# Four stages of a graph-network kernel: ScalarE's order in two convolutions and a relational stage, and the order of stores in a weighting stage

## The chip, the cores and the metric

The kernel runs on one core of a Trainium2 chip. The time is device microseconds of that core, from the first to the last instruction of one execution, with a little launch time around it. The engines are TensorE (PE; PEld are its weight loads), VectorE (DVE), ScalarE (ACT), GpSimd (POOL, which here issues the indexed gathers) and SyncE (SP, which issues all other transfers). Each takes its own instructions in order, and semaphores tie them together.

## The reference

The input is x, 100000 nodes by 64 features, with 50000 edges sorted by destination. Four graph layers follow one another, each with a layer norm in front and its input added behind:

```python
h = relu(layernorm(x)); x = x + gcn(h)        # two graph convolutions:
#   conv: h' = h @ W; msg = h'[src] * dinv[src] * dinv[dst]; out = segment_sum(msg, dst) + b
h = relu(layernorm(x)); x = x + relational_attention(h)
#   msg = h[src] @ W_r[edge_type], weighted by softmax over a node's edges, summed by node,
#   + bias, layernorm * g + b, relu
h = relu(layernorm(x)); x = x + rgcn(h)       # two relational convolutions, batch norm between:
#   out = sum over r of mean(h[src] of type r) @ w[r]  +  h @ root + b
h = relu(layernorm(x)); x = x + edge_attention(h)
```

Where a node has no incoming edge, each layer's result there depends on its own row alone. The kernel computes those rows in the same loops as the edges.

## The kernel before

The program is a chain of stages, each ended by a barrier of all engines. A stage walks over the 50000 edges in 49 chunks of 128 partitions by 8 edges (T = 8), 64 features each, and, where nodes are handled, over 49 chunks of 128 by 16 nodes. A chunk's number is `c.index`, its parity `c.k`. Nearly every tile exists twice, once for each parity, so a chunk can reuse what the chunk two before it has freed. `ready(eng, sems, c)` waits until chunk c has been produced, `free(eng, sems, c)` until chunk c - 2 has been consumed. Nothing reorders work: the code of each engine is its queue.

The helpers set what stands in a row. `leading` on ACT and PE runs `first(c+1)`, then `second(c)`. `trailing` on ACT runs `first(c+1)`, `second(c)`, `third(c-1)`. `streamed` on SP runs `loads(c)`, `early(c-1)`, `late(c-4)`. `skewed` on DVE runs `front(c+1)`, `middle(c)`, `back(c+1)`, `finish(c-lag)`. The last instruction of a step raises the semaphore on which another engine waits.

The four stages that the change touches, with the prefix of their tiles in the profile:

- **First convolution (`ca`)**. POOL gathers rows `g`. DVE copies them out (`x`), centres them, and norms them to `h`. PE turns `h` (`t_ps`), ACT copies the turned rows (`ht`), PE multiplies by the weights (`m_ps`), ACT copies the products (`m`), DVE sums them along the edges (`s`, `sum_along`). Beside it PE brings `g` to `o_ps`, and ACT writes `kept`, that is `o_ps` times the 0/1 column `off` made by DVE. A second norm runs on `u` (`usq`, `uvar`, `usd`, `h_next`): squares and root on ACT, the rest on DVE.
- **Second convolution (`cb`)**. The same path without the first norm. SP also loads node rows `nx`, PE adds a constant row to them in `o_ps` (1024 columns a chunk), and ACT copies that to `ny`. DVE multiplies the running sums by `DINV_DST`, adds a bias and `target` (`y`), and norms `y` through `u`, `usq`, `uvar`, `usd` to `h_next`, which belongs to the chunk two before the one that ACT is at.
- **Weighting (`w1` in the code, `w` in the profile)**. SP loads `m` and `base`; DVE scales, sums (`s`), centres and norms (`y`) and writes `full`; SP stores `s` and `full`.
- **Second relational stage (`rb`)**. DVE adds gathered rows to `x`; ACT copies them doubled to `hs` (step `norm`); PE turns them (`ts_ps`); ACT reads the turned rows out to `hst` and makes `nht` from the loaded node rows `nz` (step `turn_out`); DVE cuts `hst` by relation (`by_rel`, semaphore `parted`); PE runs 64 products (`m_ps`), then for the chunk before 16 products of `nht` (`o_ps`, step `inactive`); ACT reads `m_ps` out to `m` (step `results`); DVE sums, and adds `o_ps` and `nx`. In `turn_out`, `free(act, n_made, c)` makes `nht` of chunk c wait for the `o_ps` products of chunk c - 2. PE's order is: turn chunk c + 1, products of c, `o_ps` products of c - 1.

Of the kernel before, what the change touches and what calls it, by code (L numbers as in the profile page):

```python
# [20 lines left out]
ALU = mybir.AluOpType  # L21
# [204 lines left out]
def build(nc, A, out):  # L226
# [33 lines left out]
    with top:  # L260
# [949 lines left out]
        def convolution(first):  # L1210
# [3 lines left out]
            with ctx:  # L1214
# [106 lines left out]
                def _(act):  # L1321
                    def norm(c):
                        if first:
                            squares(act, x[c.k][:, :, :], sq[c.k][:, :, :], centred, squared, c)
                            deviation(act, var[c.k][:, :], sd[c.k][:, :], summed, rooted, c)
                            squares(act, u[c.k][:, :, :], usq[c.k][:, :, :], ucentred, usquared, c)
# [4 lines left out]
                    def next_norm(c):  # L1331
                        squares(act, u[c.k][:, :, :], usq[c.k][:, :, :], ucentred, usquared, c)
                        next_root(c)

                    def product(c):
# [4 lines left out]

                        ready(act, m_made, c)
                        free(act, s_ready, c)
                        nc.scalar.activation(m[c.k][:, :, :], m_ps[c.k][:, :].rearrange("p (t d) -> p t d", d=D),
                                             ACT.Copy).then_inc(m_ready[c.k], 1)
                        if first:
# [8 lines left out]
                            next_root(c)  # L1354
                        else:
# [4 lines left out]
                            if not (isinstance(c.half, int) and c.half == 0):  # L1360
                                next_norm(at(c.half - 1, c.k))
# [45 lines left out]
                def _(dve):  # L1407
# [5 lines left out]
                    def front(c):  # L1413
                        ready(dve, gathered, c, 16 * T)
                        if first:
# [6 lines left out]
                            free(dve, kept_ready, c)  # L1422
                            dve.tensor_scalar(off[c.k][:, :], g[c.k][:, :, D + 1], 0.0, None,
                                              ALU.is_equal).then_inc(off_ready[c.k], 1)
# [51 lines left out]
                    def finish(c):  # L1476
# [39 lines left out]
        def carry(tag, raw, table=None, more=None, stats=False, base=None):  # L1516
# [3 lines left out]
            with ctx:  # L1520
# [53 lines left out]
                def _(dve):  # L1574
# [7 lines left out]
                    if more == "scaled":  # L1582

                        st.link(dve.scalar_tensor_tensor(lead[:, :], carried[:, :], slots[:, 0, DINV_DST, 0:1],
                                                         lead[:, :], ALU.mult, ALU.add))
                    else:
                        st.link(dve.tensor_tensor(lead[:, :], lead[:, :], carried[:, :], ALU.add))
# [392 lines left out]
        def weighted():  # L1980
            ctx = ExitStack()
            with ctx:
# [22 lines left out]
                def _(sp):  # L2005
# [10 lines left out]
                    def late(c):  # L2016
                        ready(sp, y_ready, c)
                        sp.dma_start(edge_cols(rows(x2), c), full[c.k][:, :, :]).then_inc(y_out[c.k], 16)
                    streamed(sp, CH, loads, early, late)
# [63 lines left out]
        def relational(first):  # L2083
            ctx = ExitStack()
            tag = "ra" if first else "rb"
            with ctx:
# [127 lines left out]
                def _(act):  # L2214
# [57 lines left out]
                    trailing(act, CH, norm, turn_out, results)  # L2272
# [674 lines left out]
```

## Time and profile before

| what | value |
|---|---|
| median of the runs shown | 6634.92 us (6623.7, 6634.92, 6676.22) |
| time of the profiled execution | 6672.99 us |
| its span, first to last instruction | 6671.3 us |
| TensorE's mean granted clock in it | 0.673 of full speed |
| busy share of the span | PE 55%, PEld 44%, DVE 71%, ACT 30%, POOL 48% |
| DMA traffic | 771.74 MB, mean 116 GB/s |

The stages follow one another, so the busy shares are means over stages with different limits. What a stage is worth is read in its own stretch of the trace. The four stages lie at about 912 to 1501 us (`ca`), 1513 to 2530 us (`cb`), 3380 to 3903 us (`w`) and 4807 to 5570 us (`rb`).

### The profile page before, as it was taken

How to read it: one execution, taken by the hardware profiler on the slowest of the kernel's cores; microseconds unless marked ns; L12 is line 12 of the kernel's file. 1: busy time of each engine (PE TensorE's matmuls, PEld its weight loads, DVE VectorE, ACT ScalarE, POOL GpSimd, SP SyncE). 2: the span in 40 equal slices, each digit the busy share in tenths (PEclk: the TensorE clock that was granted, in tenths of full speed). 3: DMA queues.
4: the chain of work that ended last, by engine and by line, in shares of the span. 5: the costliest groups of instructions: out<-in, count | busy, mean ns of one | idle time of the engine just before them, and what ended most of it. 6: DMA issues, size and time to landing. Idle time of an engine off the chain costs nothing. (4 is left out here: it accounts for less than half of the span.)

```text
span 6671.3 us, 83190 instructions
## 1 busy us (share of the span) xinstructions
PE 3701.0 (55%) x20524; PEld 2961.9 (44%) x20547; DVE 4719.6 (71%) x10001; ACT 1974.2 (30%) x4181; POOL 3187.8 (48%) x3171
## 2 busy tenths in 40 slices
PE   6425545543333345999800038888688985444443
PEld 3212222221111115999800037777488985444442
DVE  9868867774444445777777758888567776888886
ACT  0013323331111112444322223333233332444443
POOL 7424456655333324555200034444255554777776
PEclk8656655555555556888755559999777777666665
DMA  1136633324333333434223346666499995343342
GB/s 54 31 104 188 187 103 94 89 91 98 101 101 105 102 99 74 94 87 91 54 74 99 98 92 123 125 125 126 94 222 253 248 248 140 108 108 108 109 108 72
DMA packets 518233, 771.74 MB, mean 116 GB/s; under 512 B 191131, under 2 KB 210053, under 8 KB 518150
## 3 DMA queue, kind: packets, MB, share of 16 engines
q1 hardware_dynamic: 412430, 670.05, 29.6%
q0 software_dynamic: 101024, 99.79, 15.8%
q10 hardware_dynamic: 4696, 1.07, 0.1%
q14 instruction: 65, 0.53, 0.0%
q8 instruction: 18, 0.29, 0.0%
HBM read 426.51 MB, written 348.28 MB: 116 GB/s over the span
## 5 line engine op out<-in xcount | busy, mean ns | idle before, releaser
L811 POOL DMA_INDIRECT cb_g<-sum0a,last_i x392 | 389.8, 994 | 549.4 <-DVEq L1433 440.3
L811 POOL DMA_INDIRECT ra_g<-x,last_i x392 | 374.8, 956 | 422.2 <-DVEq L2367 312.4
L811 POOL DMA_INDIRECT rb_g<-sum2a,last_i x392 | 408.1, 1041 | 310.9 <-DVEq L2367 179.3
L811 POOL DMA_INDIRECT a_g<-h,last_i x392 | 385.9, 984 | 317.5 <-DVEq L1834 207.4
L1875 PE MATMUL rb_m_ps<-wrel,rb_by_rel 128*128 128x64 f32 x3136 | 486.3, 333 | 68.5 <-DVEq L2384 68.5
L1875 PEld LDWEIGHTS rb_m_ps<-wrel,rb_by_rel 128*128 128x128 f32 x3136 | 480.8, 248 | 75.5 <-DVEq L2384 75.5
L811 POOL DMA_INDIRECT ca_g<-x_info,src_i x392 | 389.4, 993 | 203.2 <-issue 115.0
L822 POOL DMA_INDIRECT out<-a_y,out_i x392 | 401.6, 1025 | 138.5 <-issue 118.6
L811 POOL DMA_INDIRECT a_g<-sum2b,last_i x392 | 395.3, 1008 | 119.5 <-issue 119.5
L1875 PE MATMUL a_m_ps<-wrel,a_by_rel 128*128 128x64 f32 x3136 | 418.6, 302 | 0.0
L1875 PEld LDWEIGHTS a_m_ps<-wrel,a_by_rel 128*128 128x128 f32 x3136 | 413.0, 218 | 0.0
L1381 PE MATMUL cb_t_ps<-ident,cb_h 128*128 128x128 f32 x196 | 54.6, 434 | 617.6 <-DVE cb_h L1437 617.6
L1875 PE MATMUL ra_m_ps<-wrel,ra_by_rel 128*128 128x64 f32 x3136 | 368.6, 280 | 0.0
L1875 PEld LDWEIGHTS ra_m_ps<-wrel,ra_by_rel 128*128 128x128 f32 x3136 | 367.2, 198 | 0.0
L2678 PE MATMUL a_t_ps<-ident,a_h 128*128 128x128 f32 x392 | 96.5, 427 | 478.0 <-DVEq L2786 478.0
L811 POOL DMA_INDIRECT nf_got<-in_x,idx_j x196 | 223.9, 1142 | 275.8 <-DMA xd<-nf_got 190.8
L1047 DVE TENSOR_REDUCE cb_uvar<-cb_usq 128x8 f32<-128x512 f32 x49 | 33.6, 686 | 428.9 <-ACT cb_usq L1043 428.9
L1381 PEld LDWEIGHTS cb_t_ps<-ident,cb_h 128*128 128x128 f32 x196 | 35.0, 217 | 644.7 <-DVE cb_h L1437 644.7
L1164 PE MATMUL nf_z_ps<-nf_ht,wblock 128*128 128x512 f32 x196 | 182.7, 1086 | 235.1 <-ACT nf_ht L1141 235.1
L816 POOL DMA_INDIRECT lead<-raw,lead_idx x1 | 1.0, 1006 | 652.3 <-DVE c_extra L1578 652.3
L1869 DVE SCALAR_TENSOR_TENSOR rb_by_rel<-rb_types,relid,rb_hst 128x1024 f32<-128x1024 bf16 x196 | 240.7, 1289 | 95.8 <-ACT rb_hst L2247 67.5
L389 PE MATMUL c_t_ps<-ident,turn 128*128 128x128 f32 x2 | 1.0, 476 | 550.8 <-DVEq L379 550.8
(622 smaller groups left out, 10956.5 us busy)
## 6 DMA issues: line engine op xcount, KB each, us to landing
x_info<-nf_x SPq DMA_DIRECT2D x48, 528.0 KB, 2.7
z_nodes<-nf_z SPq DMA_DIRECT2D x49, 512.0 KB, 3.0
rb_nz<-z_nodes SPq DMA_DIRECT2D x49, 512.0 KB, 13.2
nf_x<-in_x SPq DMA_DIRECT2D x48, 512.0 KB
cb_nx<-in_x SPq DMA_DIRECT2D x48, 512.0 KB
x_kept<-cb_ny SPq DMA_DIRECT2D x48, 512.0 KB, 3.7
rb_nx<-x_kept SPq DMA_DIRECT2D x48, 512.0 KB, 9.5
out<-rb_ny SPq DMA_DIRECT2D x48, 512.0 KB, 7.6
```

The source lines that it names most:

```text
L389: nc.tensor.transpose(result[:, 0:P], turn[:, :], ident[:, :]).then_inc(turned, 1)
L811: return pool.indirect_dma_start(out=tile, out_offset=None, in_=dram_t, in_offset=bass.IndirectOffsetOnAxis(ap=idx, axis=0))
L816: return pool.indirect_dma_start(out=tile, out_offset=None, in_=dram_t, in_offset=bass.IndirectOffsetOnAxis(ap=idx, axis=0), bounds_check= ...
L822: return pool.indirect_dma_start(out=dram_t, out_offset=bass.IndirectOffsetOnAxis(ap=idx, axis=0), in_=tile, in_offset=None, bounds_check= ...
L1047: dve.reduce_sum(var, sq, AX.X).then_inc(summed[c.k], 1)
L1164: last = nc.tensor.matmul(z_ps[c.k][:, j * 512:(j + 1) * 512], wblock[:, ROOT1, :], ht[c.k][:, j * 512:(j + 1) * 512], start=True, stop=True)
L1381: last = nc.tensor.transpose(t_ps[c.k][:, j * P:(j + 1) * P], h[c.k][:, 2 * j:2 * j + 2, :].rearrange("p t d -> p (t d)"), ident[:, :])
L1869: st.mark(dve.scalar_tensor_tensor(by_rel[:, rr, :], types[:, :], relid[:, rr:rr + 1], turned[:, :], ALU.is_equal, ALU.mult))
L1875: last = nc.tensor.matmul(m_ps[:, t * D:(t + 1) * D], by_rel[:, rr, t * P:(t + 1) * P], wrel[:, which, rr, :], start=(rr == 0), stop=(rr = ...
L2678: last = nc.tensor.transpose(t_ps[:, t * P:(t + 1) * P], h[c.k][:, t, :, :].rearrange("p a d -> p (a d)"), ident[:, :])
```

## The change

In `ca`, ACT's squares of `u` for a chunk move from its own `norm` step to behind the `usd` root of the chunk before, and DVE makes `off` after it has copied and centred `x`, from `cur` rather than from `g`. In `cb`, ACT's step `next_norm` (squares `usq`, root `usd`) moves from behind the `ny` copy to ahead of the `m` readout; that readout is cut into eight pieces that multiply by `DINV_DST` on the way, and DVE's multiplication by it goes away. As those pieces read `cur`, DVE's `front` now waits until `m` of chunk c - 2 has been read. What the sum carries from one partition to the next is now scaled too, so `carry` adds it unscaled. In the weighting, SP stores `full` of chunk c - 1 right after it has issued `base` of chunk c, and no longer in `late`. In `rb`, ACT runs `turn_out` of a chunk ahead of `norm` of the next.

```diff
                             squares(act, x[c.k][:, :, :], sq[c.k][:, :, :], centred, squared, c)
                             deviation(act, var[c.k][:, :], sd[c.k][:, :], summed, rooted, c)
-                            squares(act, u[c.k][:, :, :], usq[c.k][:, :, :], ucentred, usquared, c)
+                            if isinstance(c.index, int) and c.index == 0:
+                                next_squares(c)
...
+                        if not first and not (isinstance(c.half, int) and c.half == 0):
+                            next_norm(at(c.half - 1, c.k))
                         ready(act, m_made, c)
                         free(act, s_ready, c)
...
+                            for t in range(T):
+                                last = nc.scalar.activation(m[c.k][:, t, :], m_ps[c.k][:, t * D:(t + 1) * D], ACT.Copy,
+                                                            scale=cur[c.k][:, DINV_DST, t:t + 1])
...
                             next_root(c)
+                            if not (isinstance(c.index, int) and c.index == CH - 1):
+                                next_squares(at(c.half, c.k + 1))
...
-                            if not (isinstance(c.half, int) and c.half == 0):
-                                next_norm(at(c.half - 1, c.k))
...
                             centre(dve, st, x[c.k][:, :, :], mean[c.k][:, :], T, centred, c)
+                            free(dve, kept_ready, c)
+                            dve.tensor_scalar(off[c.k][:, :], cur[c.k][:, DINV_SRC, :], 0.0, None,
+                                              ALU.is_equal).then_inc(off_ready[c.k], 1)
                         else:
+                            free(dve, m_ready, c)
...
-                            st.link(dve.tensor_tensor(y[c.k][:, :, :], s[c.k][:, :, :], bc(fcur[:, DINV_DST, :], T),
-                                                      ALU.mult))
-                            st.link(dve.tensor_tensor(y[c.k][:, :, :], y[c.k][:, :, :], rb(B2_L0, T), ALU.add))
+                            st.link(dve.tensor_tensor(y[c.k][:, :, :], s[c.k][:, :, :], rb(B2_L0, T), ALU.add))
...
+                        if not (isinstance(c.index, int) and c.index == 0):
+                            store(prev(c))
...
+                        for k in range(1, 4):
+                            turn_out(at(0, k))
+                            norm(at(0, k + 1))
+                            results(at(0, k - 1))
+                        with act.Fori(2, pairs) as i:
+                            for k in range(2):
+                                turn_out(at(i, k))
+                                norm(at(i, k + 1))
+                                results(at(i, k - 1))
```

ACT in the loop of the second convolution, one chunk, before (`usq` and `usd` belong to the chunk two earlier):

```order
L1339 ACTIVATE cb_ht0<-cb_t_ps0 128x512
L1343 ACTIVATE cb_m0<-cb_m_ps0 128x512
L61 REGISTER_ALU
L1358 ACTIVATE cb_ny0<-cb_o_ps0 128x1024
L1043 ACTIVATE cb_usq0<-cb_u0 128x512
L1051 ACTIVATE cb_usd0<-cb_uvar0,eps 128x8
```

and the same chunk now:

```order
L1343 ACTIVATE cb_ht0<-cb_t_ps0 128x512
L1043 ACTIVATE cb_usq0<-cb_u0 128x512
L1051 ACTIVATE cb_usd0<-cb_uvar0,eps 128x8
L1354 ACTIVATE cb_m0<-cb_m_ps0,cb_cur0 128x64 x8
L61 REGISTER_ALU
L1372 ACTIVATE cb_ny0<-cb_o_ps0 128x1024
```

Squares and root now stand behind the copy of the turned rows, ahead of both readouts of PE's products.

ACT in the second relational stage, two chunks, before (`rb_hs` is `norm`, `rb_hst` and `rb_nht` are `turn_out`, `rb_m` is `results`):

```order
L2226 ACTIVATE rb_hs1<-rb_x1 128x1024
L2247 ACTIVATE rb_hst0<-rb_ts_ps,bn_col 128x1024
L2251 ACTIVATE rb_nht0<-rb_nz0,bn_col 128x1024
L2269 ACTIVATE rb_m1<-rb_m_ps1,rb_wcur1 128x64 x8
L2226 ACTIVATE rb_hs0<-rb_x0 128x1024
L2247 ACTIVATE rb_hst1<-rb_ts_ps,bn_col 128x1024
L2251 ACTIVATE rb_nht1<-rb_nz1,bn_col 128x1024
L2269 ACTIVATE rb_m0<-rb_m_ps0,rb_wcur0 128x64 x8
```

and the same place now:

```order
L2260 ACTIVATE rb_nht0<-rb_nz0,bn_col 128x1024
L2235 ACTIVATE rb_hs1<-rb_x1 128x1024
L2278 ACTIVATE rb_m1<-rb_m_ps1,rb_wcur1 128x64 x8
L2256 ACTIVATE rb_hst1<-rb_ts_ps,bn_col 128x1024
L2260 ACTIVATE rb_nht1<-rb_nz1,bn_col 128x1024
L2235 ACTIVATE rb_hs0<-rb_x0 128x1024
L2278 ACTIVATE rb_m0<-rb_m_ps0,rb_wcur0 128x64 x8
```

The doubled copy `rb_hs` of the next chunk now stands behind both instructions of `turn_out`, `rb_nht` among them.

## Rows read from the trace of the kernel before

**Rows 1.** Stages cb, rb: us; busy PE, PEld, DVE, ACT, POOL; PEclk; DMA share; GB/s.

```profile
1513.00:2530.00 1017.00, 372.17 (x1078) 183.80 (x1078) 477.02 (x1031) 146.13 (x245) 389.75 (x392) 0.58 0.38 101
4807.00:5570.00 763.00, 650.49 (x4312) 642.29 (x4312) 526.28 (x886) 246.40 (x539) 408.08 (x392) 0.74 0.92 235
```

**Rows 2.** VectorE's groups by line in cb: busy us, mean ns, idle before.

```profile
L1490 DVE TENSOR_TENSOR cb_y<-cb_s,cb_fcur 128x512 f32<-128x512 f32 x49 | 33.9, 692 | 1.7
...
L1047 DVE TENSOR_REDUCE cb_uvar<-cb_usq 128x8 f32<-128x512 f32 x49 | 33.6, 686 | 428.9 <-ACT cb_usq L1043 428.9
```

**Rows 3.** Order of time in cb, one chunk: start us, us, engine, [idle before].

```profile
2007.16 0.20 DVE L1429 COPY cb_cur<-slots 128x64 f32 x1
...
2008.96 0.69 DVE L1437 SCALAR_TENSOR_TENSOR cb_h<-cb_x,cb_cur 128x512 f32<-128x512 f32 x1
...
2016.35 0.82 PE L352 MATMUL cb_o_ps<-row_parts,ones 1*128 1x512 bf16 x3
2017.29 1.02 ACT L1358 ACTIVATE cb_ny<-cb_o_ps 128x1024 f32<-128x1024 f32 x1 [4.12 <-PE cb_o_ps L352]
...
2018.86 0.69 DVE L1047 TENSOR_REDUCE cb_uvar<-cb_usq 128x8 f32<-128x512 f32 x1 [9.21 <-ACT cb_usq L1043]
...
2027.73 0.19 DVE L1429 COPY cb_cur<-slots 128x64 f32 x1
```

**Rows 4.** GpSimd's group by line in cb.

```profile
L811 POOL DMA_INDIRECT cb_g<-sum0a,last_i x392 | 389.8, 994 | 549.4 <-DVEq L1433 440.3 <-issue 106.1 <-POOLq L281 3.0
```

**Rows 5.** Who waited for whom in ca: us in total, times, longest.

```profile
DVE ca_off L1423 <- ACT ca_kept L1351: 68.2, 46, 1.9
POOL ca_g L811 <- PE ca_o_ps L352: 52.9, 34, 3.0
```

**Rows 6.** Order of time in ca, one chunk.

```profile
1210.72 1.74 ACT L1351 ACTIVATE ca_kept<-ca_o_ps,ca_off 128x64 f32<-128x64 f32 x8
...
1212.50 0.17 DVE L1423 TENSOR_SCALAR ca_off<-ca_g 128x8 f32<-128x8 f32 x1 [1.17 <-ACT ca_kept L1351]
...
1213.87 0.69 DVE L1670 SCALAR_TENSOR_TENSOR ca_x<-ca_mean,ca_x 128x512 f32<-128x512 f32 x1
```

**Rows 7.** Who waited for whom in the weighting.

```profile
DVE w_full L2067 <- DMA x<-w_full: 43.5, 46, 2.0
```

**Rows 8.** Who waited for whom in rb.

```profile
DVE rb_by_rel L1869 <- ACT rb_hst L2247: 67.5, 38, 1.9
```

**Rows 9.** Order of time in rb, two chunks.

```profile
5167.07 13.92 PE L1875 MATMUL rb_m_ps<-wrel,rb_by_rel 128*128 128x64 f32 x64 [4.01 <-DVEq L2384]
...
5180.78 3.73 PE L2331 MATMUL rb_o_ps<-wblock,rb_nht 128*128 128x128 f32 x16
...
5185.99 7.25 PE L1875 MATMUL rb_m_ps<-wrel,rb_by_rel 128*128 128x64 f32 x64
...
5189.56 1.06 ACT L2226 ACTIVATE rb_hs<-rb_x 128x1024 f32<-128x1024 f32 x1 [2.08 <-DVEq L2369]
...
5193.08 2.00 PE L2331 MATMUL rb_o_ps<-wblock,rb_nht 128*128 128x128 f32 x16
...
5195.18 1.24 ACT L2251 ACTIVATE rb_nht<-rb_nz,bn_col 128x1024 f32<-128x1024 f32 x1 [3.47 <-PE rb_o_ps L2331]
```

**Rows 10.** A stretch inside the slow product of Rows 9, columns as in Rows 1.

```profile
5168.00:5180.00 12.00, 12.00 (x58) 12.00 (x58) 7.53 (x14) 2.15 (x2) 5.70 (x5) 0.50 1.00 295
```

**Rows 11.** TensorE in order of time: three places in rb, one in the first relational stage.

```profile
5079.83 13.67 PE L1875 MATMUL rb_m_ps<-wrel,rb_by_rel 128*128 128x64 f32 x64 [1.96 <-DVEq L2384]
...
5539.17 1.00 PE L1875 MATMUL rb_m_ps<-wrel,rb_by_rel 128*128 128x64 f32 x8
...
4857.58 1.91 PE L2295 MATMUL rb_ts_ps<-ident,rb_hs 128*128 128x128 f32 x8
4859.28 13.75 PE L1875 MATMUL rb_m_ps<-wrel,rb_by_rel 128*128 128x64 f32 x64
...
4312.06 3.54 PE L2284 MATMUL ra_st_ps<-ra_pair,ra_fcur 128*8 128x512 f32 x4 [1.54 <-ACT ra_pair L2233]
```

More of the change, by code:

```diff
@@ L1325, in norm, with next_squares @@
                             deviation(act, var[c.k][:, :], sd[c.k][:, :], summed, rooted, c)
-                            squares(act, u[c.k][:, :, :], usq[c.k][:, :, :], ucentred, usquared, c)
+                            if isinstance(c.index, int) and c.index == 0:
+                                next_squares(c)
+                    def next_squares(c):
+                        squares(act, u[c.k][:, :, :], usq[c.k][:, :, :], ucentred, usquared, c)
                     def next_root(c):
@@ L1331, in next_norm @@
                     def next_norm(c):
-                        squares(act, u[c.k][:, :, :], usq[c.k][:, :, :], ucentred, usquared, c)
+                        next_squares(c)
                         next_root(c)
@@ L1339, in product @@
                         nc.scalar.activation(ht[c.k][:, :], t_ps[c.k][:, :], ACT.Copy).then_inc(ht_ready[c.k], 1)
+                        if not first and not (isinstance(c.half, int) and c.half == 0):
+                            next_norm(at(c.half - 1, c.k))
                         ready(act, m_made, c)
                         free(act, s_ready, c)
-                        nc.scalar.activation(m[c.k][:, :, :], m_ps[c.k][:, :].rearrange("p (t d) -> p t d", d=D),
-                                             ACT.Copy).then_inc(m_ready[c.k], 1)
+                        if first:
+                            nc.scalar.activation(m[c.k][:, :, :], m_ps[c.k][:, :].rearrange("p (t d) -> p t d", d=D),
+                                                 ACT.Copy).then_inc(m_ready[c.k], 1)
+                        else:
+                            for t in range(T):
+                                last = nc.scalar.activation(m[c.k][:, t, :], m_ps[c.k][:, t * D:(t + 1) * D], ACT.Copy,
+                                                            scale=cur[c.k][:, DINV_DST, t:t + 1])
+                            last.then_inc(m_ready[c.k], 1)
                         if first:
@@ L1421, in front @@
                                                     g[c.k][:, :, D + 1]))
-                            free(dve, kept_ready, c)
-                            dve.tensor_scalar(off[c.k][:, :], g[c.k][:, :, D + 1], 0.0, None,
-                                              ALU.is_equal).then_inc(off_ready[c.k], 1)
                             st.link(dve.tensor_copy(x[c.k][:, :, :], g[c.k][:, :, 0:D]))
@@ L1581, in _ @@
                     dve.wait_ge(got, 32 if base is not None else 16)
[L1582 to L1587, printed above, removed]
+                    st.link(dve.tensor_tensor(lead[:, :], lead[:, :], carried[:, :], ALU.add))
                     if more is not None:
@@ L2014, in early, with store @@
                         sp.dma_start(base[c.k][:, :, :], edge_cols(rows(x1d), c)).then_inc(base_in[c.k], 16)
-                    def late(c):
+                        if not (isinstance(c.index, int) and c.index == 0):
+                            store(prev(c))
+                    def store(c):
                         ready(sp, y_ready, c)
                         sp.dma_start(edge_cols(rows(x2), c), full[c.k][:, :, :]).then_inc(y_out[c.k], 16)
-                    streamed(sp, CH, loads, early, late)
+                    streamed(sp, CH, loads, early, lambda c: None)
+                    store(at(CH // 2, 0))
                     for k in range(2):
@@ L2271, in results @@
                         last.then_inc(m_ready[c.k], 1)
-                    trailing(act, CH, norm, turn_out, results)
+                    if first:
+                        trailing(act, CH, norm, turn_out, results)
+                    else:
+                        pairs = CH // 2
+                        norm(at(0, 0))
+                        turn_out(at(0, 0))
+                        norm(at(0, 1))
+                        for k in range(1, 4):
[7 more added lines that the diff above has]
+                                results(at(i, k - 1))
+                        turn_out(at(pairs, 0))
+                        results(at(pairs, -1))
+                        results(at(pairs, 0))
                     if first:
```

## The prediction

> **What bounds the kernel now.** I read the time by stage first, since stages do not overlap; then, in each stage that the change touches, who waited for whom; then one or two chunks in order of time, to see which wait ends last.
>
> In the second convolution no engine is busy for half of the stage's 1017 us, DVE with 477 us most [rows 1]. DVE waited 428.9 us of it ahead of `uvar`, 8.75 us a chunk, for ACT's squares [rows 2]. In order of time [rows 3]: DVE finishes `h` at 2009.65, PE turns it and works until 2017.17, ACT copies `ny` at 2017.29, and only then come the squares, and `uvar` starts at 2018.86. These squares belong to a chunk two earlier, and their input was ready long before. The wait comes from ACT's order, not from data.
>
> In the first convolution DVE waits 68.2 us for ACT's `kept` before it writes `off`, ahead of its own main path [rows 5]. In the weighting it waits 43.5 us for the store of `full` [rows 7]. In the second relational stage PE is busy for 650 of 763 us, the DMA engines for 92% [rows 1]. DVE waits there 67.5 us for the turned rows [rows 8], but it is PE whose speed changes: the same 64 products take 13.92 us or 7.25 us [rows 9]. Inside the slow one the granted clock is 0.50, that is 1.2 GHz [rows 10].
>
> **Second convolution.** ACT now takes `usq` and `usd` right behind `ht`. Will they be in time? Call the start of DVE's chunk (`cur`) time 0. `h` ends at 2.5, PE ends at 10.0, `ny` starts at 10.1 [rows 3]; behind it stand `ht` and `usq`, each half as wide as `ny` with its 1.02 us, so `usq` is done by 12.2. DVE's chunk without the wait is 20.57 - 9.21 = 11.36 us, less the removed multiplication at (33.9 + 1.7) / 49 = 0.73 us [rows 2], so 10.63 us; its next `uvar` comes 2.5 us into the next chunk, at 13.1. That leaves 0.9 us of slack, so the wait goes, all 428.9 us, with 35.6 us of multiplications: 464 us. Added: seven more ACT instructions a chunk. `kept` shows eight such pieces at 1.74 us [rows 6]; PE's products for `m` are there some 3 us after `h`, so `m` is read by 7.4, ahead of `ny`, and the new wait in DVE's `front`, with `h`, PE and the later gathers queued behind it, asks for it at 21.3. It costs nothing unless `m` comes 14 us late. `usd` waits for DVE's `uvar` ahead of `m`; that ends at 3.5, before PE's products. SP's five transfers a chunk keep their order, and none waits longer than now.
>
> Next late are DVE itself at 10.6 us and POOL, whose gathers need (389.8 + 106.1) / 49 = 10.1 us a chunk [rows 4]. So POOL alone would allow some 20 us more than I count. I take 460 us; 400 if PE's part is 2 us longer than shown and eats the slack (1.2 us by 49 chunks), 470 at POOL's pace.
>
> **First convolution.** `off` moves behind the copy and the centring. From `off` to the end of centring are 2.06 us (1212.50 to 1214.56) [rows 6], and no wait for `kept` was longer than 1.9 us [rows 5], so the 68.2 us go. POOL is next late: only 52.9 us of its idle time is a wait for another engine [rows 5]. The moved squares are behind `usd` and ahead of DVE's need by the length of its `h_next` step. I take 50 us, from 20 (PE's `o_ps` frees the gather buffer no earlier than now) to 57.
>
> **Weighting.** The store of `full` now leaves one chunk earlier, with some 10 us to land. SP's waits come in the order in which DVE raises them (`s` of c, `full` of c - 1), so the `m` load behind the new wait still leaves a chunk ahead. I take 43 us, 20 to 44. `carry` loses a scale: nothing.
>
> **Second relational stage.** `hst` no longer waits for the next chunk's `hs`, which removes up to 67.5 us of DVE's waits [rows 8]. But the new order has a cost that the diff does not show. `nht` of chunk c waits until PE has finished `o_ps` of c - 2: at 5195.18 it starts 0.10 us after PE's end, with 3.47 us of idle ACT before it [rows 9]. Before, only `m` stood behind it. Now `hs` of c + 1 does, and PE's next work after those `o_ps` products is to turn just that `hs`. So between PE's `o_ps` and its next turning stand `nht` 1.24, `hs` 1.06 and the hops, 2.4 us in which PE must idle, every chunk, however far ahead DVE is. PE's loop is then, at full clock: products 7.1 (5185.99 to 5193.08), `o_ps` 2.0, idle 2.4, turning 0.9 (half of the slow 1.7), 12.4 us. At 1.2 GHz: 13.7 (5167.07 to 5180.78), 3.7, 2.4, 1.7 (4857.58 to 4859.28), 21.5 us [rows 9, 11].
>
> Which clock? Idle PE has been followed by the low one here. Of the eight products that came after 1.7 to 2.9 us of idle, like the one in [rows 11] after 1.96 us, seven took 12.2 us or more. In the first relational stage 1.54 us of idle was enough for `st_ps` to take 3.54 us. And a slow turning does not bring the clock back: behind the 1.91 us one the products took 13.75 us throughout [rows 11]. So most chunks run slow, 7 in 8: 0.875 by 21.5 + 0.125 by 12.4 = 20.4 us. Now it is (5539.17 - 4859.28) / 47 = 14.5 us [rows 11]. 48 chunks by 5.9 is 283 us; I take +270, as the clock is at times back within `o_ps`. The bounds are 48 by (21.5 - 14.5) = +336, and -61: 763 us at a DMA share of 0.92 leave 702 us [rows 1]. I take a value near the upper end, as the nearest rows are those after idle.
>
> On that floor the Trainium skill speaks otherwise: its page "DMA: Bandwidth & Descriptors", section Specifications, puts the memory's limit for one core at about 358 GB/s, where the stage moved 235 at that share. By the page the transfers would not bind and the loop of 12.4 us would, 49 by 12.4 = 608 us. That would make the lower bound -155; the trace, with its engines 92% busy, bears out the 702, and neither touches my sum.
>
> **The sum.** -460 - 50 - 43 + 270 = -283 us. The profiled execution took 6672.99 us, so 6390 by its own time. The median of the runs is 38 us lower, 0.6%; the same step from 6634.92 gives 6352, and I say 6350.
>
> **The rivals.**
>
> - *The clock stays up in the relational stage* or the idle is hidden. For it: 12.4 us a chunk is shorter than now, and one of the eight products after such an idle ran fast. Against it: the other seven, and that the idle recurs in every chunk. The stage ends at its DMA floor, -61: 6635 - 460 - 50 - 43 - 61 = 6021, about 6020. Chance 0.15. With the page's rate it would be about 5930, for which I see no row; its share of that chance is small, 0.03.
> - *The gain in the second convolution falls short*, because the slack of 0.9 us is not there: with 2 us a chunk still waited, some 100 us are missing, 6450. For it: two chains end within a microsecond. Against it: PE's part was measured after 13 us without work, and can hardly be longer. Chance 0.10.
> - *Slower than before*: the wait for squares becomes a wait for `nx`. SP issues `nx` of c + 2 only when PE is done with c, at 10.2 in my count, and it is needed two chunks later at 5.5; at 10.63 us a chunk that leaves 16.6 us to land. If it takes L, the chunk lasts (L + 4.7) / 2. Against +270 in the relational stage and -93 elsewhere, the kernel is slower from 16.7 us a chunk on, L = 28.7 us; at L = 36 nothing is gained and the time is 6635 + 177 = 6812. Against it: the stage moves 101 GB/s, would move 183, and the relational stage moves 235. Chance 0.03.
>
> **How the numbers follow.** My forecast, with the relational stage between 17 and 21.5 us a chunk, has 0.72; its own range is 6270 to 6450. The range for all reaches lower, to 6150, for a stage in which about half of the chunks run slow, and up to 6450; it leaves out most of the first rival and the last one. 1%, 66 us, is about what a measurement of this kernel can tell from no change. Every case but the last, and the worst of the second, ends below 6569: faster 0.95, same 0.02, slower 0.03.
>
> **What would show it.** In the second convolution the 428.9 us ahead of `uvar` near zero, chunks of 10.6 to 11 us, a stage of 550 to 580 us. In the first no wait of `off` for `kept`, and DVE or POOL as bound at 10.3 us a chunk. In the weighting no wait for the store. In the relational stage a new wait of PE's turning for `hs`, some 2.4 us by 49, products mostly at 13.7 us, granted clock well under 0.74, DMA share well under 0.92, and a stage of about 1030 us. The forecast is wrong if PE's products run at 7.25 us in most chunks there, or if `uvar` still waits for more than a microsecond a chunk.

## The result, and the profile after

The median went from 6647.92 us (6623.7 to 6676.22) to 6471.98 us (6458.41 to 6476.87): a ratio of 0.9731, interval 0.9685 to 0.9776. That is a gain of 176 us, where 283 were forecast, and 6472 lies above the range of 6150 to 6450. The profiled execution took 6470.92 us, with a span of 6469.2.

The four stages of the changed kernel, in the order ca, cb, w, rb; columns as in [rows 1], which has cb and rb of the kernel before:

```profile
912.00:1448.00 536.00, 279.67 (x833) 155.94 (x833) 415.22 (x1227) 211.46 (x686) 387.06 (x392) 0.58 0.35 96
1460.00:2121.00 661.00, 380.17 (x1078) 183.57 (x1078) 443.30 (x982) 200.25 (x588) 396.68 (x392) 0.61 0.87 155
2960.00:3441.00 481.00, 0.48 (x1) 0.18 (x1) 397.43 (x891) 145.72 (x491) 0.87 (x1) 0.50 0.33 107
4344.00:5367.00 1023.00, 871.28 (x4312) 857.93 (x4312) 528.18 (x884) 242.67 (x539) 383.37 (x391) 0.58 0.73 175
```

The edges of a stage are a matter of choice, so I compare each loop from the first to the last start of one tile:

| loop | before | after | difference | forecast |
|---|---|---|---|---|
| ca, first to last `h` | 557.5 | 503.4 | -54 | -50 |
| cb, first to last `y` | 967.2 | 614.8 | -352 | -460 |
| w, first to last `full` | 499.0 | 456.5 | -43 | -43 |
| rb, first to last `y` | 687.2 | 944.3 | +257 | +270 |

Three terms of the sum came out within 13 us. The second convolution brought 108 us less than its term, and 108 us added to 6350 is 6458. So the question is what held the second convolution at (614.8 / 48) = 12.8 us a chunk, where 10.6 to 11 were forecast.

**Second convolution.** VectorE's groups there, answering to [rows 2]:

```profile
L1047 DVE TENSOR_REDUCE cb_uvar<-cb_usq 128x8 f32<-128x512 f32 x49 | 33.4, 683 | 90.9 <-ACT cb_usq L1043 90.9
...
L1442 DVE COPY cb_cur<-slots 128x64 f32 (+1 forms) x49 | 9.8, 200 | 47.7 <-DMA cb_g<-sum0a,last_i 47.5
```

The wait ahead of `uvar` is down from 428.9 to 90.9 us, but not gone. What ScalarE waited for in the same stage (us in total, times, longest):

```profile
ACT cb_ny L1372 <- DMA x_kept<-cb_ny: 209.9, 27, 11.4
```

Before the change one `ny` waited for that, for 4.3 us. `ny` of a chunk needs the buffer of two chunks earlier, and so the landing of its store. One such place in order of time, all engines:

```profile
1794.78 0.33 SPq L1289 DMA_DIRECT2D x_kept<-cb_ny  x1
...
1796.51 1.74 ACT L1354 ACTIVATE cb_m<-cb_m_ps,cb_cur 128x64 f32<-128x64 f32 x8 [1.98 <-PE cb_m_ps L1403]
...
1805.71 2.09 SPq L1289 DMA_DIRECT2D x_kept<-cb_ny  x1
1807.87 1.02 ACT L1372 ACTIVATE cb_ny<-cb_o_ps 128x1024 f32<-128x1024 f32 x1 [9.62 <-DMA x_kept<-cb_ny]
1808.79 0.59 ACT L1343 ACTIVATE cb_ht<-cb_t_ps 128x512 f32<-128x512 f32 x1
1809.27 0.63 ACT L1043 ACTIVATE cb_usq<-cb_u 128x512 f32<-128x512 f32 x1
...
1809.93 0.69 DVE L1047 TENSOR_REDUCE cb_uvar<-cb_usq 128x8 f32<-128x512 f32 x1 [5.80 <-ACT cb_usq L1043]
```

ScalarE has nothing to do for 9.62 us, since it stands at `ny`; the turned rows, the squares and then VectorE stand behind it. The store that this `ny` waits for is the one issued at 1794.78 (the one at 1805.71 is the next), so it took 13 us to land. The transfers land late everywhere in this stage. Its queues in the kernel before, 1600 to 2450 us (packets, MB, share of 16 engines; then KB each and median us from issue to landing):

```profile
q1 hardware_dynamic: 29759, 75.93, 25.5%
q0 software_dynamic: 10724, 11.01, 12.1%
...
x1d<-cb_y SPq DMA_DIRECT2D x41, 256.0 KB, 2.0
cb_target<-xd SPq DMA_DIRECT2D x41, 256.0 KB, 3.0
cb_g<-sum0a,last_i POOLq DMA_INDIRECT x336, 3.0
```

and in the changed kernel, 1560 to 2050 us:

```profile
q0 software_dynamic: 9714, 9.97, 52.2%
q1 hardware_dynamic: 27403, 69.79, 39.8%
...
cb_target<-xd SPq DMA_DIRECT2D x38, 256.0 KB, 10.5
...
x1d<-cb_y SPq DMA_DIRECT2D x37, 256.0 KB, 6.9
cb_g<-sum0a,last_i POOLq DMA_INDIRECT x303, 7.5
```

Landings take 2.5 to 3.5 times as long. In the kernel before, the gathers (q0) and SyncE's transfers (q1) took turns. In one chunk, from 1991 to 1999 us, this was the only queue at work,

```profile
q0 software_dynamic: 197, 0.20, 24.3%
```

and from 2002 to 2009 us this:

```profile
q1 hardware_dynamic: 508, 1.26, 53.4%
```

In the changed kernel, from 1799 to 1812 us, both run together:

```profile
q0 software_dynamic: 249, 0.25, 45.7%
q1 hardware_dynamic: 822, 2.13, 45.6%
```

A packet's mean time is the queue's share, times 16 engines, times the length of the window, divided by its packets. A packet of the gathers took 0.121 x 16 x 850 / 10724 = 0.15 us before and 0.522 x 16 x 490 / 9714 = 0.42 us now; a packet of the others (q1) 0.12 and 0.11. The DMA engines are 92% busy at 163 GB/s.

**Second relational stage.** TensorE there, answering to [rows 9, 11], first by line, then in order of time:

```profile
L1881 PE MATMUL rb_m_ps<-wrel,rb_by_rel 128*128 128x64 f32 x3136 | 647.6, 407 | 2.3 <-DVEq L2411 2.3
...
L2322 PE MATMUL rb_ts_ps<-ident,rb_hs 128*128 128x128 f32 x392 | 69.8, 335 | 144.9 <-ACT rb_hs L2235 144.9
```

```profile
4896.92 1.24 ACT L2260 ACTIVATE rb_nht<-rb_nz,bn_col 128x1024 f32<-128x1024 f32 x1 [15.26 <-PE rb_o_ps L2358]
...
4898.07 1.04 ACT L2235 ACTIVATE rb_hs<-rb_x 128x1024 f32<-128x1024 f32 x1
...
4899.16 1.09 PE L2322 MATMUL rb_ts_ps<-ident,rb_hs 128*128 128x128 f32 x8 [2.34 <-ACT rb_hs L2235]
...
4900.09 13.09 PE L1881 MATMUL rb_m_ps<-wrel,rb_by_rel 128*128 128x64 f32 x64
...
4912.97 3.73 PE L2358 MATMUL rb_o_ps<-wblock,rb_nht 128*128 128x128 f32 x16
```

`nht` waits for PE's `o_ps`, `hs` for `nht`, and PE for `hs`: 2.34 us of idle in 45 of the 49 chunks, and here 64 products in 13.09 us behind it. Of the 49 groups of products 46 took 12.95 us or more and three 7.26 to 8.14; the granted clock fell from 0.74 to 0.58, and VectorE's wait for `hst` from 67.5 [rows 8] to 39.2 us.

**The two small ones.** In the first convolution VectorE no longer waits for `kept` [rows 5], and GpSimd's wait for PE is down from 52.9 us to this:

```profile
POOL ca_g L811 <- PE ca_o_ps L352: 4.9, 16, 0.3
```

In the weighting the wait of `full` for its store [rows 7] is gone.

### The profile page after: what moved, and what is told of

Same layout as the page of the kernel before. It is cut to its first block and busy times, and to the rows that moved or that the text cites. A ratio compares the mean times of both kernels' runs of the same rounds, so it can differ in the third digit from the quotient of the medians.

```text
span 6469.2 us, 83488 instructions
## 1 busy us (share of the span) xinstructions
PE 3900.1 (60%) x20547; PEld 3155.7 (49%) x20547; DVE 4689.2 (72%) x9952; ACT 2015.8 (31%) x4524; POOL 3165.4 (49%) x3171
## 5 line engine op out<-in xcount | busy, mean ns | idle before, releaser
L811 POOL DMA_INDIRECT rb_g<-sum2a,last_i x392 | 384.3, 980 | 567.5 <-DVEq L2394 446.1
L1881 PE MATMUL rb_m_ps<-wrel,rb_by_rel 128*128 128x64 f32 x3136 | 647.6, 407 | 2.3 <-DVEq L2411 2.3
L1881 PEld LDWEIGHTS rb_m_ps<-wrel,rb_by_rel 128*128 128x128 f32 x3136 | 646.1, 321 | 2.7 <-DVEq L2411 2.7
L1881 PE MATMUL a_m_ps<-wrel,a_by_rel 128*128 128x64 f32 x3136 | 405.4, 296 | 0.0
L1881 PEld LDWEIGHTS a_m_ps<-wrel,a_by_rel 128*128 128x128 f32 x3136 | 399.9, 212 | 0.0
L2705 PEld LDWEIGHTS a_t_ps<-ident,a_h 128*128 128x128 f32 x392 | 76.9, 223 | 487.8 <-DVEq L2813 487.8
L2260 ACT ACTIVATE rb_nht<-rb_nz,bn_col 128x1024 f32<-128x1024 f32 x49 | 60.8, 1240 | 740.4 <-PE rb_o_ps L2358 705.5
L1875 DVE SCALAR_TENSOR_TENSOR a_by_rel<-a_types,relid,a_ts_ps 128x1024 f32<-128x1024 bf16 x196 | 238.0, 1277 | 62.8 <-PE a_td_ps L1802 51.0
L1875 DVE SCALAR_TENSOR_TENSOR rb_by_rel<-rb_types,relid,rb_hst 128x1024 f32<-128x1024 bf16 x196 | 243.6, 1304 | 45.8 <-ACT rb_hst L2256 39.2
## 6 DMA issues: line engine op xcount, KB each, us to landing
rb_nz<-z_nodes SPq DMA_DIRECT2D x49, 512.0 KB, 10.6
```

The costliest lines, as they stand in the source:

```text
L811: return pool.indirect_dma_start(out=tile, out_offset=None, in_=dram_t, in_offset=bass.IndirectOffsetOnAxis(ap=idx, axis=0))
L1875: st.mark(dve.scalar_tensor_tensor(by_rel[:, rr, :], types[:, :], relid[:, rr:rr + 1], turned[:, :], ALU.is_equal, ALU.mult))
L1881: last = nc.tensor.matmul(m_ps[:, t * D:(t + 1) * D], by_rel[:, rr, t * P:(t + 1) * P], wrel[:, which, rr, :], start=(rr == 0), stop=(rr = ...
L2260: nc.scalar.activation(nht[c.k][:, :], nz[c.k][:, :], ACT.Relu, bias=bn_col[:, 1:2], scale=bn_col[:, 0:1]).then_inc(nht_ready[c.k], 1)
L2705: last = nc.tensor.transpose(t_ps[:, t * P:(t + 1) * P], h[c.k][:, t, :, :].rearrange("p a d -> p (a d)"), ident[:, :])
```

## The experiments

All times of loops below are from the first to the last start of the tile named, as in the table. Unless a ratio is given, times of whole kernels are medians. The kernel before, measured again beside the runs, had medians of 6663 to 6678 us where it had 6647.92 above, so a difference between whole kernels of different groups can be off by some 30 us. Loops vary too: the second convolution's loop, with the same code, took 614.8 to 623.2 us in the traces of five kernels here, and the relational stage's in its old order 687.2 and 714.7. The runs read by their loops alone (without node rows, with the same rows, with `m` in one piece, with two parts undone) were executed once each.

**The store of `ny` earlier.** SyncE's row in the second convolution:

```diff
                             sp.dma_start(nx[c.k]..., nodes_of(A["x"], c)).then_inc(nx_in[c.k], 16)
+                            if not (isinstance(c.half, int) and c.half == 0):
+                                store_ny(at(c.half - 1, c.k))
...
-                            ready(sp, ny_ready, c)
-                            sp.dma_start(nodes_of(x_kept, c), ...).then_inc(ny_out[c.k], 16)
```

> The changed kernel, with one edit in the second convolution: SyncE stores ny of chunk c right behind the load of nx for chunk c + 2, one chunk earlier than now, and no longer between the fetch of target and the store of h_next. In the changed kernel ScalarE waits 209.9 us (27 times) ahead of ny for the store of ny of two chunks earlier to land, and the turned rows, the squares and VectorE's uvar stand behind that. Theory A (the store leaves too late in SyncE's row): the 209.9 us go, uvar's 90.9 us of idle fall below 20, the stage goes from about 650 to 560-590 us, the kernel from 6472 to 6385-6410. Theory B (the store lands late because the transfers themselves are the limit, at a DMA share of 0.87 of the stage): the wait only moves to the gathers, the stage stays above 630 us and the kernel above 6450. Theory C (the slack of 0.9 us that the prediction counted ahead of uvar is not there, whatever the store does): ScalarE no longer waits for the store, but uvar still waits about 2 us a chunk for squares, and the stage stays above 630 us.

6469.56 us, ratio to before 0.9691 (0.9653 to 0.9729): no gain that can be told from the changed kernel's 0.9731. The loop took 611.8 us. The waits in its second convolution:

```profile
ACT cb_ny L1379 <- PE cb_o_ps L352: 149.0, 49, 4.8
...
DVE cb_cur L1449 <- DMA cb_g<-sum0a,last_i: 65.5, 21, 12.9
DVE cb_s L1526 <- DMA x1d<-cb_y: 61.5, 18, 7.1
...
DVE cb_uvar L1047 <- ACT cb_usq L1043: 9.5, 8, 3.4
```

`ny` waits for no store any more, and `uvar` for 9.5 us in all 49 chunks, so theory C falls. That is at 12.7 us a chunk; that the slack ahead of `uvar` is there at 10.84 us too, the run without node rows shows below. But VectorE now waits 127 us for gathers and for the store of `y`, whose landing takes 14.3 us in the median, from 6.9 (1560 to 2050 us in both): the wait moved to other transfers, as theory B has it. Theory A falls.

**The old order in the second relational stage.** ScalarE runs `trailing(act, CH, norm, turn_out, results)` there again.

> The changed kernel with ScalarE's order in the second relational stage put back: copy of the next chunk's rows ahead of reading out the turned rows. Theory A (the new order costs what the prediction counted, +270 us, all in that stage): 6472 - 260 = about 6210, stage 760-770 us, granted clock there 0.74 again. Theory B (the stage is slower for another reason, such as the state in which the stages ahead of it leave the clock or the transfers): the stage stays above 900 us and the kernel above 6350.

6237.93 us, ratio 0.9327 (0.9282 to 0.9372), 234 us less than the changed kernel; the loop of rb 714.7 us against 944.3, 27 of 49 groups of products fast (below 9 us). By the two ratios, (0.9731 - 0.9327) x 6647.92, the difference is 269 us, which shows how far the medians of two groups can be trusted. Theory A, by the median 28 us above its number; its loop is that much longer than the 687.2 us of the same order in the kernel before.

**`nht` behind `hs`.**

```diff
                                                 scale=bn_col[:, 0:1]).then_inc(ht_ready[c.k], 1)
+
+                    def node_rows(c):
                         ready(act, nz_in, c, 16)
                         free(act, n_made, c)
                         nc.scalar.activation(nht[c.k][:, :], nz[c.k][:, :], ACT.Relu, bias=bn_col[:, 1:2],
...
                                 turn_out(at(i, k))
                                 norm(at(i, k + 1))
+                                node_rows(at(i, k))
                                 results(at(i, k - 1))
```

> The changed kernel with the read-out of turned rows split in the second relational stage: hst of chunk c, then hs of chunk c + 1, and only then nht of chunk c (which waits for PE's o_ps products), then the results. Theory A (not the early hst costs time, but nht in front of hs): PE's 144.9 us ahead of turning go below 50, VectorE's wait for hst stays under 45 us, the stage takes 700 to 765 us, the kernel 6145 to 6215. Theory B (hst ahead of hs is itself what makes PE wait, since hs then leaves ScalarE 1.2 us later): turning still waits over 100 us and the stage stays above 900 us, the kernel above 6350.

6222.44 us, ratio 0.9319 (0.9282 to 0.9356); the loop 702.4 us. TensorE's turning in it:

```profile
L2328 PE MATMUL rb_ts_ps<-ident,rb_hs 128*128 128x128 f32 x392 | 59.0, 300 | 41.6 <-ACT rb_hs L2235 41.6
```

The wait ahead of it is 41.6 us instead of 144.9, and VectorE waits 4.0 us for `hst`. Theory A in its mechanism, with the kernel 7 us above its range and the stage, 782 us, 17 above. `hst` stands ahead of `hs` here too, so that part of the edit is harmless; it is `nht` in front of `hs` that costs.

**Filler for the idle time.** The order of the change stays; PE does 16 more products:

```diff
                             inactive(prev(c))
+                        if not first and not (isinstance(c.index, int) and c.index == CH - 1):
+                            again(at(c.half, c.k + 1))
+
+                    def again(c):
+                        ready(pe, ht_ready, c)
+                        for t in range(16):
+                            a = t % T
+                            nc.tensor.transpose(ts_ps[:, a * P:(a + 1) * P], hs[c.k][:, a, :, :]..., ident[:, :])
```

> The changed kernel with filler work in the second relational stage: after its o_ps products PE turns the present chunk's rows again, 16 products instead of idling 2.3 us ahead of the next turning (their result is written over and not used). ScalarE's order stays as changed. Theory A (the idle itself costs 2.3 us a chunk, and the rest of the 260 us is the low clock that follows idle): the 64 products run mostly near 7.3 instead of 13.7 us, the granted clock in the stage is over 0.75, and the stage takes 750 to 850 us, the kernel 6200 to 6300. Theory B (the low clock is not brought about by that idle): the products stay at 13.7 us, the filler adds about 1.1 us a chunk (3.4 us slow, less 2.3 us of idle), and the stage takes 1060 to 1090 us, the kernel 6510 to 6540.

6221.75 us, ratio 0.932 (0.9283 to 0.9358), with more work on PE and nothing else changed. By line and in order of time:

```profile
L1881 PE MATMUL rb_m_ps<-wrel,rb_by_rel 128*128 128x64 f32 x3136 | 421.5, 304 | 5.6 <-DVEq L2420 5.6
```

```profile
4717.03 1.09 PE L2322 MATMUL rb_ts_ps<-ident,rb_hs 128*128 128x128 f32 x8 [0.59 <-ACT rb_hs L2235]
4717.96 7.34 PE L1881 MATMUL rb_m_ps<-wrel,rb_by_rel 128*128 128x64 f32 x64
4725.14 2.00 PE L2367 MATMUL rb_o_ps<-wblock,rb_nht 128*128 128x128 f32 x16
4726.98 1.91 PE L2359 MATMUL rb_ts_ps<-ident,rb_hs 128*128 128x128 f32 x16
4729.48 1.09 PE L2322 MATMUL rb_ts_ps<-ident,rb_hs 128*128 128x128 f32 x8 [0.59 <-ACT rb_hs L2235]
4730.41 7.26 PE L1881 MATMUL rb_m_ps<-wrel,rb_by_rel 128*128 128x64 f32 x64
...
4747.60 1.97 PE L2322 MATMUL rb_ts_ps<-ident,rb_hs 128*128 128x128 f32 x8 [6.35 <-ACT rb_hs L2235]
4749.36 13.84 PE L1881 MATMUL rb_m_ps<-wrel,rb_by_rel 128*128 128x64 f32 x64
```

Theory A. 39 of 49 groups now run in about 7.3 us, and turnings after the filler are 12.45 us apart, where the prediction had 12.4 for the high clock. After 6.35 us of idle, here the wait for late data, the products take 13.84 us again. So it is the clock after idle that made the stage slow, and not the 2.3 us themselves. The granted clock of the stage is 0.85, where it was 0.58. The stage takes 782 us at a DMA share of 0.92, the same as with `nht` behind `hs`, where the clock was 0.73: PE's clock is no longer what holds it.

**No node rows in the second convolution's loop.**

```diff
-                            sp.dma_start(nx..., nodes_of(A["x"], c)).then_inc(nx_in[c.k], 16)
+                            if isinstance(c.half, int) and c.half == 0: sp.dma_start(nx...)
...
-                            ready(sp, ny_ready, c)
-                            sp.dma_start(nodes_of(x_kept, c), ny[c.k]...).then_inc(ny_out[c.k], 16)
...
                     streamed(sp, CH, loads, early, late)
+                        for j in range(CH):
+                            c = at(j // 2, j % 2)
+                            sp.dma_start(nodes_of(x_kept, c), ny[c.k]...).then_inc(ny_out[c.k], 16)
```

> The changed kernel, with the node rows taken out of the second convolution's loop: nx is loaded for the first two chunks alone (PE goes on using those rows), and the 49 stores of ny are issued in a row after the loop, so that x_kept holds wrong rows. All engines do the work they did; some 50 of the 100 MB leave the loop. The time is read from the loop alone, from the first to the last y, 615 us in the changed kernel (12.8 us a chunk). Theory A (the transfers collide: a gather's packet takes 0.42 us on the mean beside the other transfers, where it took 0.15 us before the change, and so every landing is late): the gathers' packets fall below 0.25 us, VectorE's waits for uvar and gathers fall below 40 us together, the chunk to 10.6 to 11.2 us, the loop to 510 to 540 us. Theory B (the pace is PE's and ScalarE's own chain, or GpSimd's issue at more than 10.4 us a chunk): the loop stays above 590 us.

The loop took 520.1 us, 10.84 a chunk. Its issues with their time to landing, 1560 to 1980 us, and then VectorE's waits:

```profile
x1d<-cb_y SPq DMA_DIRECT2D x38, 256.0 KB, 2.4
cb_target<-xd SPq DMA_DIRECT2D x38, 256.0 KB, 4.0
```

```profile
DVE cb_cur L1447 <- DMA cb_g<-sum0a,last_i: 19.9, 14, 7.9
...
DVE cb_uvar L1047 <- ACT cb_usq L1043: 6.7, 9, 0.9
```

Theory A: with the same instructions on every compute engine and half of the bytes, the landings are near those before the change, `uvar` hardly waits, and the loop comes within 13 us of what the prediction gave it (967.2 - 460 = 507). A gather's packet took 0.322 x 16 x 420 / 9858 = 0.22 us. What fills the chunk now is GpSimd, which waits for no other engine in the loop:

```profile
L811 POOL DMA_INDIRECT cb_g<-sum0a,last_i x392 | 402.1, 1026 | 131.6 <-issue 128.6
```

That is (402.1 + 128.6) / 49 = 10.83 us a chunk, of 10.84.

**The same rows gathered again and again.** `last_i[:, e:e + 1]` becomes `last_i[:, t:t + 1]`.

> The changed kernel, where each chunk of the second convolution gathers the rows of the first chunk again (the same 8 columns of indices), so that all gathers read the same 1024 rows; the values are wrong, and the number of packets and bytes is the same. Theory A1 (the gathers' packets take 0.42 us since they run beside 1.8 MB of other transfers a chunk, wherever the rows lie): the loop stays at 12.4 to 13 us a chunk, 595 to 625 us from the first to the last y. Theory A2 (they take that long because the rows lie scattered in memory): packets below 0.25 us, the loop at 510 to 550 us.

The loop took 607.2 us, the packets 0.483 x 16 x 490 / 10003 = 0.38 us. Where the rows lie hardly matters (theory A1).

**`m` in one piece.**

```diff
-                                last = nc.scalar.activation(m[c.k][:, t, :], ..., scale=cur[c.k][:, DINV_DST, t:t + 1])
+                        nc.scalar.activation(m[c.k][:, :, :], m_ps[c.k]..., ACT.Copy).then_inc(m_ready[c.k], 1)
...
-                            free(dve, m_ready, c)
...
+                            st.link(dve.tensor_tensor(y[c.k], s[c.k], bc(fcur[:, DINV_DST, :], T), ALU.mult))
```

> The changed kernel, with the new read-out of m in the second convolution undone: ScalarE reads m in one piece, VectorE multiplies by DINV_DST again, the new wait in VectorE's front and the scaled sums are gone. What stays of the change there is the squares' place. Theory A (the stage is held by the late landing of transfers, so VectorE's 0.73 us a chunk lie beside them): the loop from the first to the last y is 610 to 630 us, as in the changed kernel with 615. Theory B (VectorE sets the pace, as the prediction has it): 615 + 36 = 645 to 655 us.

The loop took 606.1 us, 9 less than the changed kernel, though VectorE has 36 us more to do. Theory A, 4 us below its range: removing the multiplication brought nothing there.

**Two small parts undone.** `squares` of `u` are back in `norm`, and the store of `full` is back in SyncE's late step.

> The changed kernel with two small parts undone, each read in its own stage: in the first convolution ScalarE's squares of u stand in its norm step again (off stays behind the copy and the centring), and in the weighting SyncE stores full in its late step again. From the first to the last h of the first convolution the kernel before took 557.5 us, the changed one 503.4; from the first to the last full 499.0 and 456.5. Theory A (off's wait for kept was what cost time in the first convolution, the store's place in the weighting): about 503 to 515 us and 497 to 501 us. Theory B (the squares' place carries the first convolution's gain): over 540 us there.

504.6 us for `h` and 499.8 for `full`: theory A. `off`'s place alone brings 53 of the first convolution's 54 us, so the squares' place adds none that shows.

**Both mended places together.**

> Both mended places together: ny stored one chunk earlier in the second convolution, and nht behind hs in the second relational stage. The first alone gave 2 us by the medians, the second 250 us. If the places are independent, 6222 less 0 to 10 us: 6210 to 6225. Rival: the earlier store changes what the later stages find, and the sum is off by over 20 us.

6224.27 us, ratio 0.933 (0.9294 to 0.9366): as with `nht` behind `hs` alone.

**The node rows moved to the relational stage.** `nx` and `ny` leave the second convolution; the relational stage, with `nht` behind `hs`, loads `A["x"]` in place of `x_kept` and adds the constant row in `o_ps`:

```diff
-                                                    wblock[:, ROOT2, :], start=True, stop=True)
+                                             wblock[:, ROOT2, :], start=j % 4 == 0, stop=False, ...)
+                        for half in range(2):
+                            last = add_row(o_ps[:, half * T * D:(half + 1) * T * D], ADD_INACTIVE)
```

> The changed kernel with nht behind hs in the second relational stage (as in the run with 6222 us), and with the node rows moved: the second convolution neither loads nx nor stores ny, PE and ScalarE have no work for them there, and the second relational stage loads the rows of x itself, to which PE adds the constant row in o_ps (6 short products more a chunk). 50 MB of transfers fall away. Theory A (the transfers' collision costs the second convolution some 95 us, as the loop without node rows took 520 us instead of 615): the loop from the first to the last y takes 505 to 530 us, and since the second relational stage, held by its transfers at about 780 us, hides 1.4 to 2.7 us of PE a chunk, the kernel takes 6222 - 95 = about 6130, up to 6170. Theory B (PE's added products come on top there, being slow at the low clock): the loop of the second convolution is as in A, the relational stage grows by 65 to 130 us, the kernel takes 6190 to 6260.

This first run of it had `start=True` in all 16 products, and its node rows came out without a part of them: 6129.1 us. The next one has all of the sum:

> The kernel of the run before with the node rows moved to the second relational stage, now with each bank's products of nht started once, so that the constant row is added to all of them and the output is the reference's. The same work, so the same time is expected: 6115 to 6165 us, the loop of the second convolution 515 to 530 us. If starting the products differently changed PE's pace, the relational stage would leave 720 us by over 20.

6143.67 us (6123.52 to 6157.57), ratio 0.9216 (0.9182 to 0.925): the fastest kernel here that computes everything. By the two ratios it takes 0.947 of the changed kernel's time. The second convolution's loop took 525.1 us, the relational one 711.9 us, against 702.4 with 6 products a chunk fewer. Theory A for the first, and for the second nearly so.

**The same, with `m` in one piece.**

> The same kernel with the new read-out of m undone in the second convolution: ScalarE reads m in one piece, VectorE multiplies by DINV_DST again (0.73 us a chunk). Beside the node rows' transfers that made no difference, 606 us against 615. Theory A (without those transfers VectorE sets the pace there, as the prediction counted): the loop from the first to the last y grows from about 525 to 550-562 us, the kernel by 25 to 36 us. Theory B (GpSimd's gathers set the pace, at 10.4 us a chunk): the loop stays within 10 us of 525, the kernel within 15.

6170.82 us, ratio 0.9275 (0.9247 to 0.9302), 27 us more by the medians; the loop 539.4 us, 14 more. Neither theory alone. The kernel without this edit in the second convolution, first its engines, then what GpSimd waited for:

```profile
1473.00:2040.00 567.00, 139.62 (x590) 124.23 (x590) 444.79 (x996) 155.45 (x541) 394.13 (x383) 0.52 0.63 89
```

```profile
POOL cb_g L811 <- issue: 128.5, 382, 5.7
```

Eight gathers take 8 x (394.13 / 383 + 128.5 / 382) = 10.92 us there, and the chunk 525.1 / 48 = 10.94; VectorE waits for gathers 21 times, 37.4 us in all. So the gathers set the pace. With the multiplication the chunk is 11.24 us, near the 11.36 that the prediction had for VectorE with it, and VectorE waits for gathers only 5 times, 20.2 us. That VectorE holds the loop then is likely, not shown: GpSimd's gathers fill that chunk too, 8 x (410.98 / 382 + 124.8 / 382) = 11.22 us, as each lasts 1.08 us in place of 1.03. What is measured is that 0.73 us less on VectorE was worth 0.3 us a chunk here, and nothing at all as long as the transfers hold the loop.

## Why the prediction missed

**The step that failed** is the second convolution's term: "I take 460 us", with "next late are DVE itself at 10.6 us and POOL". It measured 352 us, and `uvar` still waited 90.9 / 49 = 1.9 us a chunk, over the one microsecond that the prediction had named as its sign of being wrong. ScalarE's order by itself did what was said of it: without the node rows' transfers a chunk takes 10.84 us and `uvar` waits 6.7 us in all. What is late next in the changed kernel is neither VectorE nor GpSimd but the landing of transfers. The prediction said of SyncE's transfers that "none waits longer than now", and looked at one landing only, that of `nx`, against a rate in GB/s. In a chunk of 20.6 us gathers and other transfers had taken turns; at 12.8 us they overlap, gathers' packets last 2.7 times as long, and the DMA share goes from 0.38 to 0.92 for 1.6 times the bytes a second. The bytes counted against the 235 GB/s of another stage hid that.

That is the larger part of the missing 108 us: without the node rows' transfers the loop is 95 us shorter. The other 13 us are missing even there, since GpSimd's gathers fill 10.83 us a chunk. The prediction's 10.1 us for them spread 106.1 us of gaps over 49 chunks, but these stood ahead of only 348 of the 392 gathers; others came after a wait for VectorE. So what is next behind the transfers is GpSimd, and not VectorE at 10.6 us.

The second rival had this size (some 100 us, 6450), but another cause, a missing slack; the run without node rows refutes the cause. The third rival named a late landing, but of a load that no engine is seen to wait for here.

The Trainium skill, "DMA: Bandwidth & Descriptors", section "Queues, rings and completion order", says that each DMA engine takes turns between the queues it has work for, a whole packet at a time. The trace agrees in so far as the two queues' shares add up to 0.92 and not to more than 1. By the memory limit of about 358 GB/s on that page of the Trainium skill, section "Specifications", 163 GB/s would have left room; the measurement decides, and with the engines 92% busy there was little.

**The other steps.** First convolution, -54 for -50: the wait of `off` for `kept` went, and `off`'s place alone did it. Weighting, -43 for -43, all of it the store's place. Second relational stage, +257 for +270: the new wait of PE's turning for `hs` (2.34 us for the 2.4 said), 46 slow groups of products of 49 for the 43 said, a share of 0.73, a clock of 0.58, a stage of 1023 us for the 1030 said. That the sum came so close is in part luck: there were more slow chunks than said, but each was shorter, 20.2 to 20.5 us (4879.93 to 4900.09, 5208.29 to 5228.81) and not 21.5, as the turning took 0.9 to 1.1 us of it (4899.16 to 4900.09, 5207.23 to 5208.29) and not 1.7. The first rival, a clock that stays up, did not happen; with the filler it did, but at another price. With the clock mostly up the stage took 782 us at a DMA share of 0.92, not the 702 of the lower bound: that bound has the DMA engines busy all of the time, and with PE out of the way their share stayed where [rows 1] had it.

**Still open** is why a gather's packet lasts longer beside other transfers. The rows' location is hardly it. In the fastest kernel the packets took 0.479 x 16 x 420 / 9776 = 0.33 us, with half of the traffic, and the loop was as quick as with 0.22 us; so the mean packet alone does not set the pace, and no run here separates it from the landings. The run without node rows takes out half of the bytes and two of SyncE's five transfers a chunk at once, so bytes and number of transfers are not told apart either. SyncE's own issuing is unlikely to be the limit: in the changed kernel it waited 434 of the stage's 661 us for other engines.

## What to carry to other kernels

When a wait goes from a loop, scale the stage's transfers to the new chunk time as one more engine, and by landing times and packets that overlap, not by bytes alone: a DMA share of 0.38 does not mean that the loop can run 2.6 times as fast. Before an order is changed, look behind each instruction for what stands in its queue, above all behind one that waits for another engine's end or for a store to land. Where PE must wait a little in every chunk, price the clock that follows, and try useful or idle products in the gap.

## What the hardware showed that was not expected

- PE did 768 more products and the kernel became 250 us faster by the medians: with 0.6 us of idle a chunk the 64 products took 7.3 us, with 2.34 us mostly 13 to 13.8 us.
- The same gathers of 256-byte rows took 0.15 us a packet at 20.6 us a chunk and 0.42 us at 12.8, with the same 1.8 MB of other transfers a chunk in both, while the others' packets stayed at 0.11 to 0.12 us.
- A store that was issued one chunk earlier ended a wait of 209.9 us, and the time did not change.
